# Deformable sampling in a MetaFormer layer: half of the value patches on ScalarE's queue, and tap loads without their zero rows

### Which function is being tuned?

```python
v = (xh @ vp_w.T + vp_b).reshape(n, h, w, c)        # values
om = (omf @ om_w.T + om_b)                          # offsets and masks, 8 groups x 9 points
...
acc = corner(y0, x0, wy0 * wx0)                     # bilinear: four corners of each point
acc = acc + corner(y0, x1, wy0 * wx1)
acc = acc + corner(y1, x0, wy1 * wx0)
acc = acc + corner(y1, x1, wy1 * wx1)
...
out = jnp.einsum('nglpc,nglp->nglc', acc, m)        # masked sum of the 9 points
out = out.reshape(n, L, c) @ op_w.T + op_b          # projection
x = x + out
```

### What does the change do?

The patches of V are split by block column: even columns are issued by SyncE as before, odd ones by ScalarE, behind the taps of the second half of a strip. The wait for the free buffer is now on both engines. The loads of the taps leave out the 7 zero rows of each part, and GpSimd clears KT once, ahead of the first of them.

```diff
+        def load_values(eng, n, s, part):
+
+            for i, by in enumerate(strips[s]):
+                for bx in range(part, NBX, 2):
+                    corner = v_pad[n, BH * by, BW * bx, 0:1]
+                    src = bass.AP(corner.tensor, corner.offset, [[WP * C, RH], [C, RW], [1, C]])
+                    eng.dma_start(V[:, s % 2, NBX * i + bx], src).then_inc(v_in[s % 2], 16)
+
+        def next_values(eng, n, s, last, part):
+            if s + 2 < NS or not last:
+                eng.wait_ge(d_mm, n * ROWS + rows_through(KC * s + KC - 1))
+                eng.sem_inc(passed, 1)
+                load_values(eng, n + (s + 2) // NS, (s + 2) % NS, part)
...
-            load_values(0, 0)
-            load_values(0, 1)
+            load_values(sp, 0, 0, 0)
+            load_values(sp, 0, 1, 0)
...
-                    if s + 2 < NS or not last:
-                        sp.wait_ge(d_mm, n * ROWS + rows_through(KC * s + KC - 1))
-                        sp.sem_inc(passed, 1)
-                        load_values(n + (s + 2) // NS, (s + 2) % NS)
+                    next_values(sp, n, s, last, 0)
...
+            nc.gpsimd.memset(KT[:], 0.0).then_inc(clear, 1)
...
-                    act.dma_start(KT[TAPP * r:TAPP * (r + 1), u % 2].rearrange("p g y w -> p g (y w)")[:, :, :size],
-                                  parts[n, r, h, :, :, c0:c0 + size]).then_inc(kt_in[u % 2], 16)
-
+                    act.dma_start(KT[TAPP * r:TAPP * r + TAPS, u % 2].rearrange("p g y w -> p g (y w)")[:, :, :size],
+                                  parts[n, r, h, :TAPS, :, c0:c0 + size]).then_inc(kt_in[u % 2], 16)
+
+            act.wait_ge(clear, 1)
             load_taps(0, 0)
+            load_values(act, 0, 0, 1)
             load_taps(0, 1)
+            load_values(act, 0, 1, 1)
...
                             load_taps(n + (u + 3) // NU, (u + 3) % NU)
+                    next_values(act, n, s, last, 1)
```

More of the change, by code:

```diff
@@ L576, in deform @@
         psP = ps("psP", [P, KC, 512])
-        w_in, sel_done = sem("w_in"), sem("sel_done")
+        w_in, sel_done, clear = sem("w_in"), sem("sel_done"), sem("clear")
         v_in = [sem(f"v_in{i}") for i in range(2)]
```

### What does the profiler show before the change?

How to read it: one execution, slowest core, us unless ns; L and a number is a source line. 1 busy time by engine, 2 the same in 40 slices (tenths; PEclk the granted TensorE clock), 3 DMA queues, 4 the chain that set the end, 5 groups by cost and what they waited for, 6 DMA issues and landing times. The chain is left out here.

```text
span 4769.0 us, 95187 instructions
## 1 busy us (share of the span) xinstructions
PE 3711.9 (78%) x32182; PEld 3072.3 (64%) x32182; DVE 2660.3 (56%) x5647; ACT 2330.0 (49%) x4538; POOL 1306.8 (27%) x1237
## 2 busy tenths in 40 slices
PE   6888888887356666667778599999999999996333
PEld 4555555554244444455778599999999999995222
DVE  2898888888433333333667755555555555553222
ACT  5666676664222222221333366666666666664222
POOL 0355555555501111111455400000000000002665
PEclk8999999998678788887555599999999999997555
DMA  4455555552278888786444534434444444444787
GB/s 148 155 169 169 157 167 176 170 171 86 78 208 223 219 218 223 216 223 192 152 154 157 169 135 149 138 138 149 153 138 138 146 154 140 138 145 138 249 251 242
DMA packets 526221, 803.65 MB, mean 169 GB/s; under 512 B 48282, under 2 KB 377852, under 8 KB 520820
## 3 DMA queue, kind: packets, MB, share of 16 engines
q1 hardware_dynamic: 418244, 497.19, 34.2%
q0 software_dynamic: 54000, 171.49, 10.8%
q10 hardware_dynamic: 53696, 131.29, 9.0%
HBM read 502.35 MB, written 297.47 MB: 168 GB/s over the span
## 5 line engine op out<-in xcount | busy, mean ns | idle before, releaser
L1561 DVE TENSOR_TENSOR h_split<-HM,h_split 128x512 fp32r<-128x512 f32 x568 | 386.8, 691 | 482.6 <-ACT h_split L1526 482.6
L1544 ACT ACTIVATE HM<-psH,b_sb 128x512 f32<-128x512 f32 x568 | 390.6, 688 | 535.2 <-PE psH L1466 535.2
L1464 PE MATMUL psY<-w_split,h_split 128*128 128x256 f32 x2272 | 633.7, 279 | 0.0
L1465 PE MATMUL psY<-w_split,h_split 128*128 128x256 f32 x2272 | 627.7, 276 | 0.0
L1466 PE MATMUL psY<-w_split,h_split 128*128 128x256 f32 x2272 | 627.5, 276 | 0.0
L414 PE MATMUL psF<-XL,dw_diag 128*128 128x512 f32 x768 | 399.5, 676 | 145.2 <-DVE F L455 145.2
L455 DVE SCALAR_TENSOR_TENSOR psF<-XL,dw_sb,psF 128x512 f32<-128x512 f32 x640 | 459.5, 745 | 61.5 <-PE psF L414 58.8
L1451 POOL DMA_DIRECT2D ye<-Y x71 | 54.1, 762 | 1566.0 <-DVE Y L1588 1521.1
L1464 PE MATMUL psH<-x_split,w_split 128*128 128x512 f32 x1136 | 442.3, 389 | 8.3 <-DVE w_split L1561 8.3
L1466 PE MATMUL psH<-x_split,w_split 128*128 128x512 f32 x1136 | 448.4, 395 | 0.0
L1465 PE MATMUL psH<-x_split,w_split 128*128 128x512 f32 x1136 | 446.3, 393 | 0.0
(11 more groups left out here) (184 smaller groups left out, 7842.1 us busy)
## 6 DMA issues: line engine op xcount, KB each, us to landing
w_sb<-in_w SPq DMA_DIRECT2D x142, 1024.0 KB, 8.1
V<-v_pad SPq DMA_DIRECT2D x704, 120.0 KB
taps_t<-KB SPq DMA_DIRECT2D x64, 768.0 KB, 3.7
KT<-taps_t ACTq DMA_DIRECT2D x144, 288.0 KB, 6.9
xe<-zero ACTq DMA_DIRECT2D x40, 1024.0 KB
p_XR<-xe SPq DMA_DIRECT2D x71, 512.0 KB, 4.7
ye<-Y POOLq DMA_DIRECT2D x71, 512.0 KB, 4.4
X<-in_x SPq DMA_DIRECT2D x64, 512.0 KB, 5.7
```

The source lines that it names most:

```text
L1464: nc.tensor.matmul(out, a[0], b[0], start=start, stop=False)
L1465: nc.tensor.matmul(out, a[0], b[1], start=False, stop=False)
L1544: nc.scalar.activation(HM[:, m % HB], psH[:, m % 2], ACT.Relu, bias=B1[:, s, m:m + 1]) \
L1561: return nc.vector.tensor_tensor(part, whole, high, ALU.subtract)
```

### How long did it take before?

| | |
|---|---|
| time, median of 3 | 4773.8 us (4764.58 to 4776.72) |
| profiled execution | 4770.6 us, span 4769.0 us |
| PE busy | 3711.9 us (78%) |
| DVE busy | 2660.3 us (56%) |
| ACT busy | 2330.0 us (49%) |
| POOL busy | 1306.8 us (27%) |
| sampling stage, matmuls of V | 1341.3 to 2251.6 us |
| V loads | 704 issues, 120.0 KB each |
| taps loads | 144 issues of 288.0 KB and 48 of 160.0 KB |

### What was expected?

The prediction took SyncE's issue of V to bound the sampling stage: 4774 less 190 of waits and slow matmuls, plus 190 of ScalarE stalls, plus 8 at the start, less a few for lighter taps, about 4775 us, range 4690 to 4855.

### What happened to the run time?

The kernel now needs 2.7% more time.

| | before | after |
|---|---|---|
| median | 4769.19 us (4 runs) | 4894.18 us (4 runs) |
| range | 4749.7 to 4776.72 | 4891.92 to 4895.36 |
| span of the profiled execution | 4769.0 us | 4893.4 us |
| first to last start of the matmuls of V | 1341.3 to 2251.6 | 1350.5 to 2374.1 |

The change makes the kernel slower: the ratio is 1.0268, 95% interval 1.0236 to 1.0300, about 125 us. Nearly all of it lies in the sampling stage: its matmuls of V start 9.2 us later and last from first to last 1023.6 us instead of 910.3 us, which is 122.5 of the 124.4 us by which the span grew.

A forecast was written before the change was run, and what follows sets the result against it.

The forecast's parts named there:

- SyncE's issues delay V: Sampling stage: SyncE's issue of V sets the pace; two queues halve it to about 12.8 us, removing about 175 us of waits.
- ScalarE's in-order queue: Sampling stage: issues block ScalarE's copies about 14 us; TensorE stalls 6 to 9 us per 24-patch strip, about 190 us.
- slow rival: Sampling stage: ScalarE's queue ring fills behind the taps and holds ScalarE longer, about 4850 us; slower overall had chance 0.43.
- the slow matmuls behind the waits: Sampling stage: slow matmuls right behind the waits for V would go too, gaining perhaps 15 us.
- the 25 rows unload the engines a little: Tap loads: 25 rows take away 7/32 of the taps' bytes, relieving the DMA engines, worth a few us.
- not full: Sampling stage: DMA engines at 0.85 were taken to have room, so the issue of V sets the pace.
- best case: Sampling stage: ScalarE's issues cost less or its stall overlaps other waits, halving it, about 4690 us; faster had chance 0.38.

### Why was the prediction wrong?

The main cause of the measured loss, 125 us (4769.19 to 4894.18), is that ScalarE issues twelve patches of V in one block in front of copies that TensorE needs. With the patches of V split over the two queues, and the taps loaded as before, the kernel took 4848.18 us against 4767.67, so this is about 80 us. Cutting the same issues into blocks of two to six, after each row of a strip's first half, gave 4761.57 us, and TensorE's waits for ScalarE's copies of A fell from 213.3 to 64.4 us. The second cause is the tap loads: with 25 rows a part instead of 32 as the only change the kernel took 4810.14 us, 42 us over, and with 28 rows instead 4760.19 us.

**Right in the main: SyncE's issues delay V, and two queues take most of those waits away.** The prediction put this at 175 us of waits that go. After the change the matmuls of V waited for no DMA of V at all; with the split alone 5.6 us of such waits were left. SyncE, which had idled 143.6 us for strips to finish, now idles 652.5 us for them. Part of this is only that TensorE comes later: with the short blocks, in a kernel as fast as the one before, 48.2 us of the waits for V were left. And the issues do not set V's arrival alone: with all patches on SyncE's queue as before, the 25-row tap loads raised the waits for V to 282.3 us.

**Right in kind, too small in size: ScalarE's in-order queue.** The prediction said that ScalarE could not copy for about 14 us, that TensorE had 5.2 to 7.7 us of work without it, and would stall 6 to 9 us a strip, 190 us in all, which would just cancel the gain. This stall is the term of the sum that failed: behind the first matmul of V it was 278.1 us (297.9 us with the start of the stage). In fifteen of the blocks of twelve, which took 12.8 to 14.9 us instead of 12.8, TensorE lost 7.8 to 13.0 us, 10.1 us in the mean. In the other seven, one an image, the twelve issues took 23.2 to 23.8 us, with single issues up to 5827 ns where the median is 824, in six of them followed by about 6 us in which ScalarE does nothing; TensorE lost 16 to 18 us each, 122 us in all. Behind the blocks of eight it lost next to nothing. The prediction had taken SyncE's pace, 1.065 us a patch, for every block. The long blocks belong to the 25-row loads: with the split and 32 rows the block at that place took 12.6 to 13.4 us in six images and 17.5 us in one. The prediction did name a longer hold of ScalarE, by a ring filling behind the taps, as its slow rival at 4850 us; no run shows whether a full ring is what held the issues.

**Wrong in sign: the slow matmuls behind the waits.** The prediction counted perhaps 15 us gained because matmuls right behind a wait would no longer be slow. The matmuls of the stage, from the first to the last of V, took 631.4 us instead of 619.7, 12 us more.

**The balance, from the waits.** Between the first and the last matmul of V the changed kernel took 113.3 us longer: TensorE was idle 392.7 us instead of 291.0, and its matmuls took the 12 us. Of the idle time, the waits for V (151.0 us behind the first matmul) are gone and the pauses named "issue" fell from 125.2 to 69.7 us; the waits for ScalarE's copies of A rose from 4.8 to 278.1 us, for the taps from none to 21.2 us, and for VectorE from 2.0 to 15.4 us. With the split alone the same stretch took 49.6 us longer, 31 us of idle time and 19 us of matmuls. That was an execution of 4827.24 us, 57 us over the profiled one of the kernel before; what the slower ones of its four executions lost besides was not traced.

The mean granted clock of the stretch was 0.81 before, 0.74 after the change and 0.77 with the split alone, but it does not price the matmuls: with the 25 rows alone it was 0.78, and they took 600.4 us, 19 us less than before. What the rows do show is the place behind a wait. In the kernel before, TensorE was idle from 1739.40 to 1749.34 us; the granted clock was 1.00 from 1740 to 1743 us and 0.50, the 1.2 GHz level, from there to 1752 us, and the 64 matmuls of V at 1749.34 took 1.58 us where those at 1737.73 had taken 0.89. The Trainium skill (TensorE: Matmul & The Clock Gate, "What's actually happening") says that the clock follows how busy TensorE has been recently; the trace agrees at this place.

**Wrong: "the 25 rows unload the engines a little".** They cost 42 us. Packets per load tell why: 130 for a patch of V (120 and 10), 144 for 32 rows of taps (128 and 16), 105 for 25 rows (100 and 5), 126 for 28 rows (112 and 14), read as one more packet for each DMA engine that takes part. By that reading 25 rows leave only 5 engines, each with 20 runs of the taps instead of 8, and a patch of V goes over 10. If the five are among the ten, they carry both, V lands later, and the mean over 16 engines falls while the busiest get busier: with the 25 rows alone the DMA share between 1400 and 2200 us was 0.64 instead of 0.81, and the wait for V rose from 174.7 to 282.3 us. With 28 rows the wait was 173.3 us again. The Trainium skill (DMA: Bandwidth & Descriptors, "Why a DMA increments its semaphore by 16 and not by 1") states the rule: the largest number up to 16 that divides the slowest dimension on both sides, and for the queues of SyncE and ScalarE the lowest-numbered engines. By that rule 32, 28 and 25 rows give 16, 14 and 5, and V (120 positions from 10 rows of an image) gives 10; the packets agree with all four. Which engines they were is the page's statement; the runs show only that V is delayed.

**Why a split without the long block still gains nothing.** The prediction's best case was about 4690 us, if ScalarE's issues cost less or overlapped other waits. With the short blocks it was 4761.57 us, against 4763.54 for the kernel before. V's waits fell from 174.7 to 48.2 us, but TensorE now waited 64.4 us for ScalarE's copies of A (4.8 before) and 41.0 us for the taps (10.5 before). Between the first and the last matmul of V it was idle 27 us less, 263.6 us instead of 291.0, and its matmuls took 21 us more, 640.7 us instead of 619.7. That they took longer is measured; why is not shown.

The DMA engines may be a further limit. In the kernel before, V's queue took 33.5% of 16 engines between 1400 and 2200 us; on ten engines that is 53.6%. With 24.0% for the taps and 23.0% for GpSimd's transfers, taken as spread over all, those ten come to an estimated 100.6%, while the mean said 81% and the prediction read a mean of 85% as "not full". This is an estimate of a nearly full engine, not a measurement; no run loaded V over more engines, and the limit stays open. Nor was it separated what the 6 us at the turn of ScalarE's loop cost by themselves: they are part of the loss of the long block, and went with it.

### What carries over to other kernels?

A DMA issue occupies its engine's in-order stream, so a dozen of them in front of a copy are a hole in that copy's engine (14.67 us here). Put them behind each small piece of work, a few at a time (blocks of up to six left this kernel as fast as before, blocks of twelve cost 80 us), and early enough to land. Count the packets of a load, and choose row counts with a large divisor up to 16: 25 rows for 32 moved fewer bytes and cost 42 us, 28 rows cost nothing. Read the DMA share as a mean, and work out the busiest engines before calling them free. And set the waits that go against those that come: a kernel can lose 126 us of one wait and be no faster.

### What did the runs show of the hardware?

- The number of packets of a load is its data runs and a rest that fits the number of its engines: 144, 126 and 105 for 32, 28 and 25 rows in four groups, and 130 for a patch of 120 runs of 1 KB.
- A second queue that issues at the same time did not by itself slow an issue: with half of V on ScalarE's queue and 32 rows of taps, a patch took 781 ns in the median there and 786 ns on SyncE's queue, and twelve in a row took 11.2 to 17.5 us behind the start of the stage. With the 25-row tap loads on the same queue it took 773 ns at least, 824 ns in the median and 5827 ns at most, and twelve in a row 12.8 to 23.8 us. What held the long ones is not shown.
- A load of 25 rows took 276 ns to issue, one of 28 rows 333 and of 32 rows 332.
- The turn of ScalarE's loop over the images, with the issues of V in one block ahead of it, came with a pause of 6.03 to 6.10 us between the last issue and the next copy, six times. With the split alone the same pauses were 6.5 to 7.8 us; with the issues cut up by row there was none above 5 us. The fetches of instructions rose from 113 to 144 packets in the first two, but to 143 in the last as well, so their number does not explain the pause.
- The cost of issues on ScalarE's queue was not in proportion to their number: none, 6 and 12 patches a strip gave 4810.14, 4799.05 and 4894.18 us.
